# Pair products of 40 fields: the output stores issued by GpSimd instead of SyncE

**Profile.** How to read it: one execution, slowest core, us unless ns; L and a number is a source line. 1 busy time by engine, 2 the same in 40 slices (tenths; PEclk the granted TensorE clock), 3 DMA queues, 4 the chain that set the end, 5 groups by cost and what they waited for, 6 DMA issues and landing times.

```text
span 253.3 us, 793 instructions
## 1 busy us (share of the span) xinstructions
PE 65.8 (26%) x248; PEld 32.6 (13%) x248; DVE 218.8 (86%) x156; ACT 33.4 (13%) x64; POOL 0.7 (0%) x6
## 2 busy tenths in 40 slices
PE   3799720605280053260900404100000000000000
PEld 2545210202040021120400101100000000000000
DVE  0999999999999999999999999999999999950000
ACT  3357200220400202022200210101000000000000
POOL 1000000000000000000000000000000000000000
PEclk9999875577566555555665555555555555555555
DMA  7999998999999999999999999999999999999996
GB/s 265 443 424 449 422 452 375 454 481 401 398 495 391 454 398 489 402 402 473 437 413 452 395 488 420 418 418 480 418 418 411 460 407 492 419 418 412 479 398 267
DMA packets 4052, 107.56 MB, mean 425 GB/s; under 512 B 592, under 2 KB 592, under 8 KB 848
## 3 DMA queue, kind: packets, MB, share of 16 engines
q1 hardware_dynamic: 3888, 107.48, 98.6%
q10 hardware_dynamic: 160, 0.03, 0.1%
HBM read 5.28 MB, written 102.24 MB: 424 GB/s over the span
## 4 chain that ended last, share of the span: by engine, by line
DVE 85%; issue 2%; DMA 1%; PE 1%; ACT 0%; DVEq 0%
DVE products L266 85%; DMA x_sb<-x_dram 1%; PE first_ps L135 0%; PE xT_ps L129 0%; ACT xw_sb L209 0%; DVEq L257 0%
## 5 line engine op out<-in xcount | busy, mean ns | idle before, releaser
L266 DVE TENSOR_TENSOR products<-xw_sb,x_sb 128x2496 f32<-128x2496 f32 (+12 forms) x156 | 218.8, 1479 | 6.5 <-ACT xw_sb L209 6.5
L166 PE MATMUL xwT_ps<-xT_sb,w_twice 64*64 64x512 f32 x76 | 32.4, 944 | 84.6 <-ACT xT_sb L217 84.6
L229 ACT COPY xw_sb<-xw_ps 128x512 f32<-128x512 f32 x19 | 11.1, 589 | 127.2 <-DVE products L266 127.2
L174 PE MATMUL xw_ps<-ident,xwT_sb 128*128 128x128 f32 x76 | 17.7, 375 | 7.9 <-ACT xwT_sb L221 7.9
L166 PEld LDWEIGHTS xwT_ps<-xT_sb,w_twice 64*64 64x64 f32 x76 | 5.0, 181 | 90.2 <-ACT xT_sb L217 88.4
L158 PE MATMUL xT_ps<-ident,x_sb 128*128 128x128 f32 x76 | 16.3, 358 | 0.0
L174 PEld LDWEIGHTS xw_ps<-ident,xwT_sb 128*128 128x128 f32 x76 | 11.4, 187 | 32.7 <-issue 24.4
L158 PEld LDWEIGHTS xT_ps<-ident,x_sb 128*128 128x128 f32 x76 | 13.0, 190 | 1.7 <-issue 1.6
L221 ACT COPY xwT_sb<-xwT_ps 128x512 f32<-128x512 f32 x19 | 11.3, 596 | 5.0 <-PE xwT_ps L166 5.0
L217 ACT COPY xT_sb<-xT_ps 128x512 f32<-128x512 f32 x19 | 11.3, 595 | 1.5 <-PE xT_ps L158 1.5
L135 PE MATMUL first_ps<-w_twice,xT_sb 64*128 64x64 f32 x16 | 3.4, 429 | 1.7 <-DMA w_twice<-w_dram 1.4
(11 more groups left out here) (1 smaller groups left out, 0.1 us busy)
## 6 DMA issues: line engine op xcount, KB each, us to landing
out_dram<-products SPq DMA_DIRECT2D x3, 5088.0 KB, 23.8
out_dram<-products SPq DMA_DIRECT2D x2, 5120.0 KB, 23.8
out_dram<-products SPq DMA_DIRECT2D x2, 4992.0 KB, 25.6
out_dram<-products SPq DMA_DIRECT2D x2, 4960.0 KB, 16.4
out_dram<-products SPq DMA_DIRECT2D x2, 4896.0 KB, 16.7
out_dram<-products SPq DMA_DIRECT2D x2, 4672.0 KB, 22.8
out_dram<-products SPq DMA_DIRECT2D x2, 3840.0 KB, 21.0
out_dram<-products SPq DMA_DIRECT2D x1, 4736.0 KB, 19.6
```

Of the source, the lines that this page charges most:

```text
L166: last = nc.tensor.matmul(xwT_ps[n % 2][d_rows, :, :], w_twice[d_rows, :], xT_sb[d_rows, n % 2, :, :], start=True, stop=True)
L174: last = nc.tensor.transpose(xw_ps[n % 2][:, k, :], xwT_sb[:, n % 2, k, :], ident[:, :])
L229: nc.scalar.copy(xw_sb[:, g * GROUP * dim:(g + 1) * GROUP * dim].rearrange("p (k c) -> p k c", c=P), xw_ps[n % 2][:, :, :]).then_inc(xw_re ...
L266: last = nc.vector.tensor_tensor(products[slot][:, at:at + later * dim].rearrange("p (j e) -> p j e", e=dim), xw_sb[:, i * dim:(i + 1) * d ...
```

**Timings so far.**

| what | value |
|---|---|
| median of three runs | 255.28 us |
| profiled execution, its own time | 254.58 us |
| its span | 253.3 us |
| VectorE busy | 218.8 us (86%) |
| TensorE, ScalarE, GpSimd busy | 65.8, 33.4, 0.7 us |
| written to HBM | 102.24 MB |
| mean rate of the DMA engines over the span | 425 GB/s |

**Computes.**

```python
PAIR_I, PAIR_J = np.triu_indices(40, k=1)
xw = jnp.einsum('bfd,de->bfe', inputs, w)
p = xw[:, PAIR_I, :] * inputs[:, PAIR_J, :]
return p.reshape(512, -1)          # f32, 512 x 49920
```

**Change tried.** The loop that issues the stores moves from SyncE's program to GpSimd's, behind the identity matrix, with the same gate and the same waits for chunks. The loads stay with SyncE, and so does the wait for all stores at the end.

```diff
@@ sync_program
             sp.dma_start(x_sb[:, most:tiles * row], x_rows[:, most:tiles * row]).then_inc(x_last_landed, DMA_DONE)
 
-            sp.wait_ge(x_most_landed, DMA_DONE)
-            for c, pairs in enumerate(chunk_pairs):
-                slot = c % SLOTS
-                sp.wait_ge(chunk_ready, c + 1)
-                sp.dma_start(out_rows[:, chunk_start[c] * dim:chunk_start[c + 1] * dim],
-                             products[slot][:, 0:pairs * dim]).then_inc(slot_free[slot], DMA_DONE)
             for slot in range(SLOTS):
                 sp.wait_ge(slot_free[slot], DMA_DONE * len(chunks[slot::SLOTS]))
@@ gpsimd_program
             nc.gpsimd.affine_select(out=ident[:, :], in_=ident[:, :], compare_op=ALU.not_equal, fill=1.0, base=0,
                                     pattern=[[-1, P]], channel_multiplier=1).then_inc(ident_ready, 1)
+
+            pool.wait_ge(x_most_landed, DMA_DONE)
+            for c, pairs in enumerate(chunk_pairs):
+                slot = c % SLOTS
+                pool.wait_ge(chunk_ready, c + 1)
+                pool.dma_start(out_rows[:, chunk_start[c] * dim:chunk_start[c + 1] * dim],
+                               products[slot][:, 0:pairs * dim]).then_inc(slot_free[slot], DMA_DONE)
```

**Outcome.** Change in run time: +0.43%.

The kernel became slower by 0.43%: 255.60 us median of 20 runs (255.28 to 256.49) against 254.54 us for the kernel before in 20 runs alternating with them (254.30 to 255.61). The ratio is 1.0043, with a 95% interval of 1.0035 to 1.0051: about 1.1 us. The profiled execution after took 255.36 us with a span of 254.0 us, so it shows 0.8 us of the 1.1.

What follows compares the result with a forecast made beforehand. The prediction took the DMA engines to bound the kernel and added one longer store start-up: 255.3 + 1.2 is 256.5 us, 8 times in 10 between 254.2 and 262.0 us.

Steps and rivals of the forecast that it cites:

- The 1.2 us: Start-up of stores from GpSimd: between nothing and 2.4 us more than before, middle 1.2 us, paid once.
- The step that failed: First store: fifth load covers most of a late start; engines run dry some 0.7 us at 38 to 44 us.
- Paid once: After the first store, VectorE's lead keeps a second store queued, so the added 1.2 us is paid once.
- The rival that did not come: VectorE's instructions hold GpSimd off throughout: 1.4 us idle at half of 22 stores, 15 us, 270 us; one in fifteen.
- The strongest way to end level: At 38 to 44 us, GpSimd's extra start-up hides under the queued store too; time stays at 255.3 us.

**Why the prediction was right, and where it was not.**

**The direction was right, and the size came out right partly by luck.** The forecast was 1.2 us slower, a start-up longer by that much and paid once; 1.1 us was measured (254.54 to 255.60 us, ratio 1.0043 with an interval of 1.0035 to 1.0051). The 1.2 us was the middle of a span from nothing to 2.4 us. The first store's start, as the profiles show it, came 0.68 us later, a little over half of it, and a smaller cost of later stores, which the forecast did not have, is in the measured time as well. The forecast of 256.5 us itself is 0.9 us too high, mostly because it started from 255.3 us, the median of three early runs, where twenty runs gave 254.54.

**The main cause is a later start of the first stores.** From the landing of the load that opens the gate to the first transfer of the first store, the profile before shows 0.87 us with SyncE and the profile after 1.55 us with GpSimd. The runs with part of the stores moved repeat this: 1.53 and 1.54 us in the two that left the first store with GpSimd, 0.86 and 0.87 us in the two that gave it to SyncE. Of the 0.68 us, 0.28 pass before GpSimd begins the issue (it begins 0.30 us after the landing, SyncE 0.02) and 0.40 between the start of the issue and the first transfer (1.25 against 0.85 us). The Trainium skill, in "DMA: Bandwidth & Descriptors", section "Latency and other measured facts", puts the first byte at about 1 us for transfers that GpSimd prepares in software and about 0.6 us for those of SyncE; the traces agree on that difference, 0.40 us, with both starts some 0.25 us longer, and add GpSimd's slower beginning to it. That this start decides the time is shown by the kernel with only the first store on GpSimd and 21 on SyncE: 255.91 us against 254.92, ratio 1.0039 with an interval of 1.0026 to 1.0052, the whole loss within the intervals. With the first four on GpSimd it was 1.0030 (1.0018 to 1.0042).

**The step that failed is the place.** The prediction said that most of a late first start is covered, because the fifth load is still moving, and that the price is paid at 38 to 44 us, where a slice of the page before showed 375 GB/s. It is the other way round. The fifth load ends at 14.7 to 15.1 us, and SyncE's first store took over from it at 14.78 us: covered exactly, with nothing to spare, so what is later than that stands open. Idle time of the engines between 14 and 16 us is 0.02 us before and 0.54 us after. In the slice at 38 to 44 us, the records of the transfers show no idle time in either kernel, and its rate was 448 GB/s after the change; 375 was how the bytes of long transfers fell into slices of 6.35 us. The kernel before does have a dry place, but at 29 us: the second store's transfers ended from 28.84 us on, the third's began at 29.12 us, and the engines stood idle for 0.20 us on the mean, in a slice that reads 422 GB/s. A slice of the page with a tenth less is not yet a gap; the transfers' own starts and ends are.

**"Paid once" was nearly right, for a reason that was not given.** The stores after the first have little cover as well. When the gap ahead of the first store was closed with a longer load behind the gate, the time did not come back (256.12 us, ratio 1.0049, against 254.72 us with the same loads and SyncE): there the second store, whose issue began at 20.1 us, began its transfers at 21.24 us, when most engines had been idle since 20.6, and the third left another gap of 0.64 us. With the first store alone back on SyncE much of the loss stayed, too (1.0030). Such gaps do not simply add up, because a store that finds the engines empty starts at a given time after its products, whatever was lost before. Counted from VectorE's first product, the third store's first transfer came after 22.57 to 22.60 us in the four profiles where SyncE issued it and a gap stood ahead of it, and after 23.11 and 23.12 us in the two where GpSimd did and the engines were empty: 0.5 us later, about what one late start costs. (In the other two with GpSimd, after 23.36 and 23.41 us, the second store's transfers had ended only 0.1 us before.) It agrees with this that the first store alone (0.39%) and the other 21 alone (0.30%) add to more than the 0.43% of all 22, though the intervals of the two, 0.12 to 0.13% to either side, leave that uncertain.

**What the prediction did not have** is a second, smaller part. With the first four stores on SyncE and 18 on GpSimd, 0.20% stays (ratio 1.0020, interval 1.0010 to 1.0031), and it goes when SyncE issues those 18 too (0.9994, interval 0.9984 to 1.0004). So about half a microsecond comes from the later stores in GpSimd's queue. The records of the transfers show two things. Of the 384 pieces of 40704 bytes, 33 take over 1.515 us with GpSimd's stores and 5 with SyncE's in that pair, 32 and 5 after and before the change; the median is 1.505 us in all four. And with the 18 on GpSimd the engines stand idle for 0.16 us at 57 us and 0.07 us at 69 us, on the mean, where they have no gap with SyncE. What makes those pieces longer was not tested, nor how much each of the two costs. 0.30% for the first four stores and 0.20% for the other 18 add to 0.5%, which agrees with the measured 0.43% within the intervals.

**The rival that did not come.** The prediction gave one chance in fifteen to VectorE holding GpSimd off throughout, at 270 us or more. VectorE was busy for 218.8 us as before, and GpSimd's issues took 0.53 us each, 0.67 for the first. The Trainium skill, in "SBUF — State Buffer", section "SBUF: two separate sides", ties the lockout to VectorE's two-port modes; no run here shows such a lockout. The 1.4 us of idle engines in the rival's price had no row behind it. The strongest way to end level, a start-up hidden under queued stores, holds for most of the later stores, but not for the first few.

**What to carry to other kernels.**

On a chain that keeps the DMA engines full, the issuer of a transfer matters where the engines would otherwise be empty: look at the first transfers after a gate, and compare the time from the event that releases the issue to the first transfer with what is still queued, to the tenth of a microsecond. Here a loss at the start of such a chain was still there at its end, 220 us later. To close the gap ahead of one transfer is of little use if the next one is just as short of cover; here the only full remedy that was run is SyncE as the issuer.

**What the runs showed of the hardware that was not expected.**

- The 16 engines do not finish together, and the end is set by the latest. Of the last store's 16 completions in the kernel before, the median came at 251.47 us and the last at 253.18 us; one engine fell behind by about 1.7 us between 27 and 31 us, where a transfer of 16 KB that belongs to neither loads nor stores shows in the records (0.92 us), and stayed behind. That this transfer is the cause was not tested.
- In GpSimd's queue more engines fall behind: 11 of the 16 completions of the last store came within 0.2 us of the first one in the kernel before, 6 after the change, and the other 10 about a microsecond later or more. After the change the median completion of the last store came at 253.30 us and the last at 253.94 us. The median is 1.8 us later, the end 0.8 us. With the first four stores on SyncE and 18 on GpSimd they came at 253.09 and 253.77 us, with all on SyncE (and the same semaphores) at 251.70 and 253.46 us: the median loses 1.4 us, of which 0.3 reach the end in these two profiles.
- The landing of the load that opens the gate differs from profile to profile, with the same loads: 13.8 us in the profile after, 13.9 us before, and 14.3 to 14.6 us in the four kernels with split stores. With one profile of each, it stays open whether the kernel or the execution makes the difference. It is as large as the effect that was looked for, so times are compared at this scale by the repeated runs, not by single profiles.
